# More fillers at the start, constants behind the embedding, and a second mixture in 64x64 products

## The chip, the cores and the metric

The kernel runs on the 8 cores of one Trainium2 chip as the same program on every core; each core computes two of sixteen images. The metric is the device time of the slowest core in microseconds. Before the change it is 130.41 us, the median of 3 runs (130.19 to 131.41).

## The reference

`x` holds 16 images of 3x96x96. Everything is in float32.

```python
h = patches(x) @ W.T                      # 36 tokens of 768 features -> 192
h = h + linear_attention(layernorm(h))    # 12 heads of 16, gelu on q and on k'v, output product
h = h + mixture0(layernorm(h))            # 16 experts + a shared one, 192 -> 128 -> 192, 4 of 16 per token
h = h + relative_attention_and_ffn(layernorm(h))   # 8 heads of 64, position weights w_pos, ffn 192 -> 384 -> 192
h = h + attention_and_mixture1(layernorm(h))

# the end of the last line, of which the change touches a part:
logits = xn2 @ w_gate                     # 8 experts
top_vals, top_idx = top_k(logits, 2)
gates_full = scatter(softmax(top_vals))   # tokens x 8
for w1, bb1, w2, bb2, g in experts:       # w1: 192 x 768, w2: 768 x 192
    hid = gelu(xn2 @ w1 + bb1)
    acc = acc + g[:, None] * (hid @ w2 + bb2)
return x + acc
```

## The kernel before

Each core keeps its two images as 72 columns (T = 72: 2 images of 36 tokens) where features lie on the partitions, and as two slots of 64 rows where tokens do. Products go through eight banks of PSUM. A table (`psum_uses`) gives each product its bank and its turn in it; `fill` waits until a bank is free, `full` says that it is written, `read` waits for that, `free` gives it back, `await_read_out` waits until somebody has read it. Nothing is scheduled by a planner: each engine has its instructions in the order in which the code writes them, so a wait of one instruction holds up all behind it on its engine.

**Fillers.** `keep_warm(key, what)` (L346 to L351) issues `WARM[what]` products of a 128x128 matrix of ones with itself into a bank that is not yet in use. They compute nothing that is read.

**The start.** SyncE's queue loads the embedding's operands in three pieces of two chunks each (`embed0` to `embed2`, 320 KB each), then `wA` and all expert weights. ScalarE's queue loads `const` (identity, masks, norms' weights) and `pos`, then small biases. TensorE does 6 fillers, the six embedding products (L424) as their pieces land, then the four products of `pos` for the relative positions (`relw`, L430), which are wanted only in the third layer, then 3 fillers, and `scaled_columns(0)` (L365). That last one needs `diag`, which VectorE makes from the statistics of the embedding (L902 to L915) and from the identity in `const`. The first attention follows (L414, L408, L452, L464, L414), with fillers between, and the second norm: 8 fillers (`norm1`), L367 and L370. ScalarE copies `relw` out of its bank (L768), GpSimd multiplies it with a mask (L325).

**The second mixture** (from L672). The 192 features of a token do not fit the 128 rows of the array: `xA` holds the first 128, and `xR` the other 64, once on partitions 0 to 63 and once on partitions 64 to 127, each in a half of a block-diagonal matrix whose other half is zero. `hidden_pair` (L372 to L387) computes two groups of 128 hidden features in one go: per side of 64 output rows one product of `xR` with 144 columns (L379) gives the left-over part of both groups, and one product of `xA` with 72 columns each gives the rest (L382, L384). An expert has three such pairs (M1 = 6 groups). ScalarE applies gelu group by group (L876), VectorE multiplies the whole expert by its share (L1127), which comes as a row spread over all partitions by a product with ones (L695), and TensorE's `down1_` adds the expert's 768 features into `yT` (L683 and L686). TensorE's order is hidden 0, 1, 2, the shares, the routing weights' transpose (L698), hidden 3, then down e and hidden e+4 in turn. At the end VectorE copies `yT`, TensorE turns it back and adds it to the residual in `base` (L709, L710), and the two images' rows are copied to `acc` and stored by ScalarE and SyncE, one image each.

A float32 product stands in the trace as two weight loads and two matmuls: "x8" are four products.

## Time and profile before

| | |
|---|---|
| median of 3 runs | 130.41 us |
| the profiled execution | 130.6 us |
| its span on the slowest core (core 4), first to last instruction | 129.1 us |
| spans of the eight cores | 124.3 to 129.1 us |
| TensorE busy | 113.4 us, 88% of the span |
| VectorE, ScalarE, GpSimd busy | 45.4, 52.7, 12.8 us |
| share of TensorE in the chain that ended last | 75% |
| fillers (L351) | 226 matmuls, 36.5 us busy |

The chain of waits is followed back from the last instruction, so what stands in it set the end. Busy time of TensorE contains fillers and, where the clock is low, twice the time of the same work elsewhere: 88% doesn't say that the engine is at its peak. The mean time of one matmul of a shape tells the clock at which it ran. A row of a timeline gives the start of its first instruction, and the distance between two starts is what the work in between took; the second number of a row holds the latency of its last instruction as well.

### The profile page before, as it was taken

Reading aid. Unit: us, or ns where it says so; the run is one execution under the profiler, and the core shown is the slowest. Engines: PE = TensorE matmul, PEld = TensorE weight load, DVE = VectorE, ACT = ScalarE, POOL = GpSimd, SP = SyncE. Lnnn points to the kernel's source line nnn. Section 1 sums busy time; section 2 is a strip of 40 time slices with the busy share of each in tenths; the row PEclk is TensorE's granted clock in tenths of the full one; section 3 lists DMA queues with packets and bytes.
Section 4 is the critical chain, followed back from the end, with each engine's and each line's share of the span. In section 5 each row is a group of like instructions: output and inputs, shape, how many; then the busy total and the mean of one; then the engine's idle time right before and its main releaser. Section 6 shows DMA issues by size and latency. Waiting matters only on the chain.

```text
span 129.1 us, 3605 instructions; the slowest of 8 cores (124.3 to 129.1 us)
## 1 busy us (share of the span) xinstructions
PE 113.4 (88%) x1356; PEld 104.7 (81%) x1356; DVE 45.4 (35%) x149; ACT 52.7 (41%) x155; POOL 12.8 (10%) x23
## 2 busy tenths in 40 slices
PE   5369989999991999989699899987999999999980
PEld 5257988999991779979699789976988797999970
DVE  5601201124367156832204441233625555111311
ACT  0400261604698327051201525635624795465401
POOL 7920030000025013000000000002000000000000
PEclk9999999999999999999959999999999999999999
DMA  2999999999999999400223995000000000000000
GB/s 36 213 263 225 397 358 348 329 248 196 235 289 398 316 300 345 176 3 5 90 26 86 367 417 235 0 0 0 5 0 0 5 3 5 0 5 5 5 0 20
DMA packets 5482, 19.20 MB, mean 149 GB/s; under 512 B 1205, under 2 KB 1688, under 8 KB 5242
## 3 DMA queue, kind: packets, MB, share of 16 engines
q1 hardware_dynamic: 4872, 18.65, 46.9%
q10 hardware_dynamic: 594, 0.33, 1.2%
q8 instruction: 11, 0.18, 0.6%
q14 instruction: 5, 0.04, 0.1%
HBM read 18.63 MB, written 0.35 MB: 147 GB/s over the span
## 4 chain that ended last, share of the span: by engine, by line
PE 75%; DVE 8%; DMA 6%; issue 6%; ACT 2%; DVEq 1%; SPq 0%; ACTq 0%
PE bank L351 19%; PE bank L379 6%; DMA place_embed<-in_embed 6%; PE bank L683 5%; PE bank L414 5%; PE bank L497 4%; PE bank L408 4%; PE bank L382 3%; PE bank L384 3%; PE bank L424 2%; PE bank L686 2%; PE bank L403 2%; PE bank L365 2%; PE bank L430 1%; PE bank L587 1%
## 5 line engine op out<-in xcount | busy, mean ns | idle before, releaser
L351 PE MATMUL bank<-ones 128*128 128x128 f32 x226 | 36.5, 318 | 1.5 <-DVE ones L947 1.5
L351 PEld LDWEIGHTS bank<-ones 128*128 128x128 f32 x226 | 33.7, 228 | 2.1 <-issue 1.7
L728 ACT ACT_TABLE_LOAD x14 | 18.0, 1283 | 4.8 <-issue 4.5
L379 PE MATMUL bank<-xR,up 128*64 128x144 f32 x164 | 17.4, 289 | 0.0
L876 ACT ACTIVATE up<-bank,const 128x72 f32<-128x72 f32 x48 | 11.0, 327 | 7.2 <-PE bank L384 7.0
L382 PE MATMUL bank<-xA,up 128*64 128x72 f32 x164 | 12.2, 226 | 0.0
L384 PE MATMUL bank<-xA,up 128*64 128x72 f32 x164 | 12.2, 226 | 0.0
L382 PEld LDWEIGHTS bank<-xA,up 128*64 128x64 f32 x164 | 11.0, 137 | 0.0
L683 PE MATMUL bank<-up,down 128*64 128x72 f32 x192 | 9.3, 227 | 0.0
L379 PEld LDWEIGHTS bank<-xR,up 128*64 128x64 f32 x164 | 8.5, 137 | 1.0 <-issue 0.8
L1127 DVE TENSOR_TENSOR up<-up,bank 128x432 f32<-128x432 f32 x8 | 4.7, 602 | 12.1 <-ACT up L876 10.8
L384 PEld LDWEIGHTS bank<-xA,up 128*64 128x64 f32 x164 | 8.5, 137 | 0.0
L683 PEld LDWEIGHTS bank<-up,down 128*64 128x64 f32 x192 | 7.9, 137 | 0.2 <-issue 0.2
L797 ACT ACTIVATE place_hidden<-bank,const 128x72 f32<-128x72 f32 x17 | 6.2, 372 | 4.1 <-PE bank L384 4.1
L424 PE MATMUL bank<-place_embed 128*128 128x192 f32 x12 | 4.7, 561 | 3.1 <-DMA place_embed<-in_embed 3.1
L902 DVE BATCH_NORM_STATS2 stats<-bank 128x6 f32<-128x192 f32 x5 | 1.8, 366 | 15.1 <-PE bank L424 7.0
L686 PE MATMUL bank<-up,down 128*64 128x72 f32 x96 | 7.1, 226 | 0.0
L424 PEld LDWEIGHTS bank<-place_embed 128*128 128x128 f32 x12 | 3.4, 325 | 4.1 <-issue 4.1
L331 POOL TENSOR_TENSOR place_act<-place_hidden 128x216 f32<-128x216 f32 (+1 forms) x6 | 3.7, 617 | 29.2 <-ACT place_hidden L798 29.2
L497 PE MATMUL bank<-down,place_act 128*128 128x192 f32 x32 | 6.1, 335 | 0.2 <-ACT acc L805 0.2
L798 ACT ACTIVATE place_hidden<-bank,const 128x72 f32<-128x72 f32 x17 | 6.3, 379 | 0.0
L747 ACT ACTIVATE std<-mv,eps 128x1 f32<-128x1 f32 x3 | 0.9, 295 | 12.5 <-DVE mv L903 12.5
(217 smaller groups left out, 155.5 us busy)
## 6 DMA issues: line engine op xcount, KB each, us to landing
up<-in_up SPq DMA_DIRECT2D x13, 576.0 KB, 14.9
down<-in_down SPq DMA_DIRECT2D x8, 576.0 KB, 24.1
down<-in_down SPq DMA_DIRECT2D x1, 1632.0 KB, 21.6
wB<-in_wB SPq DMA_DIRECT2D x1, 1344.0 KB
place_embed<-in_embed SPq DMA_DIRECT2D x3, 320.0 KB, 7.5
wA<-in_wA SPq DMA_DIRECT2D x1, 576.0 KB
wC<-in_wC SPq DMA_DIRECT2D x1, 576.0 KB
up<-in_up SPq DMA_DIRECT2D x1, 384.0 KB, 16.0
```

Source lines behind the costliest of these rows:

```text
L351: mm(b[:, 0:128], ones[:, :], ones[:, :], start=True, stop=True)
L379: mm(b[r, at:at + 2 * T].rearrange("p (k i t) -> p k i t", k=2, t=TOK), wr[:, r], blocks, start=first, stop=False, skip_group_check=True)
L382: mm(by_image(b[r, at:at + T]), wa[:, r], x, start=False, stop=False, skip_group_check=True)
L384: ins = mm(by_image(b[r, at + T:at + 2 * T]), wb[:, r], x, start=False, stop=last, skip_group_check=True)
L414: last = mm(o[:, 0:n], src[0:rows, c, :], w[0:rows, c, at:at + n], start=start and c == 0, stop=c == 1)
L424: last = mm(b[:, 0:D], embed[:, k, 0:ROWS], embed[:, k, ROWS:], start=k == 0, stop=k == KC - 1)
L497: full(mm(b[:, 0:D], a0[:, e, :], down0[:, e, :], start=True, stop=True), key)
L683: mm(y[r, 0:T], down1[:, e, k, r], hg[:, e, k, :], start=e == 0 and k == 0, stop=False, skip_group_check=True)
L686: last = mm(y[r, T:2 * T], down1[:, e, k, 128:D], hg[:, e, k, :], start=False, stop=e == E1 - 1 and k >= M1 - 2, skip_group_check=True)
L728: activation(warm[:, warmed[0]:warmed[0] + 1], ones[:, 0:1], f)
L798: last = activation(g0[:, g % 2, i], x[:, i, 1], ACT.Identity, bias=bias[:, 1:2])
L876: last = activation(hg[:, e, m], b[:, m * T:(m + 1) * T], ACT.Gelu, bias=c_("up1_bias")[:, e * M1 + m:e * M1 + m + 1])
```

## The change

At the start, 12 fillers instead of 6 stand ahead of the embedding, and 3 new ones ahead of its last piece. `const` and `pos` move from ScalarE's queue to SyncE's, behind the embedding (`const`, `wA`, `pos`). The products of `pos` move from behind the embedding to the end of the first attention, ahead of the 8 fillers of the second norm; ScalarE's copy of them moves as well.

In the second mixture `hidden1` takes two experts at a time and two banks. The left-over features are no longer multiplied in a block-diagonal matrix of 144 columns: for each side of output rows and for each half of the array's rows there is a product of 64 rows, 64 output rows and 72 columns. The groups of one parity go to one bank, those of the other to the other. The shares of seven experts come in one product of 504 columns. The eighth expert is not multiplied by its share ahead of its down product: its down product is made token by token (L741 of the changed kernel) into a bank of its own, half of it ahead of the last products into `base` and half behind them, and VectorE scales it by the routing weight and adds `base`, which ScalarE has copied. Both stores then wait for that one instruction.

```diff
-WARM = {"start": 6, "norm0": 3, ...
+WARM = {"start": 12, "embed": 3, "norm0": 3, ...
@@ SyncE
                 load(sp, f"embed{i}", embed[:, k:k + n], a["embed"][:, k:k + n])
+            load(sp, "const", const[:, :], a["const"])
             load(sp, "wA", wA[0:C], a["wA"])
+            load(sp, "pos", pos[:, :], a["pos"])
@@ TensorE, start
+            spare = fill(pe, ("xT", 0, 0))
             for i, (k0, n) in enumerate(EMBED_LOADS):
+                if i == len(EMBED_LOADS) - 1:
+                    for _ in range(WARM["embed"]):
+                        mm(spare[:, 0:128], ones[:, :], ones[:, :], start=True, stop=True)
                 loaded(pe, f"embed{i}")
...
-            loaded(pe, "pos")
-            b = fill(pe, ("relw",))
-            for m in range(4):
-                last = mm(b[:, m * REL:(m + 1) * REL], pos[:, REL + m * 128:REL + (m + 1) * 128], pos[:, 0:REL],
-                          start=True, stop=True)
-            full(last, ("relw",))
             keep_warm(("xT", 0, 0), "norm0")
+            loaded(pe, "const")
             scaled_columns(0)
@@ TensorE, behind the first attention's output product: the block removed above, ahead of
             keep_warm(("xT", 1, 0), "norm1")
@@ TensorE, second mixture
-            def hidden1(e):
-                loaded(pe, f"up1_{e}")
-                b = fill(pe, ("hid1", e))
-                for q in range(M1 // 2):
-                    w = [up1[:, e, i * 128:(i + 1) * 128] for i in (2 * q, 2 * q + 1, M1 + q)]
-                    last = hidden_pair(b, 2 * q * T, q == 0, q == M1 // 2 - 1, *w, 1)
-                full(last, ("hid1", e))
+            def hidden1(pair):
+                b = [fill(pe, ("hid1", pair, k)) for k in range(2)]
+                for at, e in enumerate((2 * pair, 2 * pair + 1)):
+                    loaded(pe, f"up1_{e}")
+                    for q in range(M1 // 2):
+                        o = (3 * at + q) * T
+                        for k in range(2):
+                            for r in sides:
+                                w = (M1 + q) * 128 + r.start
+                                mm(by_image(b[k][r, o:o + T]), up1[sides[k], e, w:w + 64], real(xR[sides[k], 1, k]),
+                                   start=at == 0 and q == 0, stop=False, skip_group_check=True)
+                for k in range(2):
+                    for at, e in enumerate((2 * pair, 2 * pair + 1)):
+                        for q in range(M1 // 2):
+                            o, w = (3 * at + q) * T, (2 * q + k) * 128
+                            for r in sides:
+                                last = mm(by_image(b[k][r, o:o + T]), up1[:, e, w + r.start:w + r.stop], real(xA[:, 1]),
+                                          start=False, stop=at == 1 and q == M1 // 2 - 1, skip_group_check=True)
+                    full(last, ("hid1", pair, k))
...
+            hidden1(0)
+            hidden1(1)
             b = fill(pe, ("wT", 1))
+            pe.wait_ge(sem("routed"), 2)
             full(nc.tensor.transpose(b[0:E1, 0:ROWS], w_route[1][:, :], ident), ("wT", 1))
+            b = fill(pe, ("share",))
+            pe.wait_ge(sem("share_ready"), 1)
+            full(mm(b[:, 0:(E1 - 1) * T], ones[:, :], share_in[:, 0:E1 - 1].rearrange("p e t -> p (e t)"),
+                    start=True, stop=True), ("share",))
...
+            for pair in range(E1 // 2 - 1):
+                down1_(2 * pair)
+                down1_(2 * pair + 1)
+                if pair + 2 < E1 // 2:
+                    hidden1(pair + 2)
+            full(down1_(E1 - 2), ("yT",))
+            b = fill(pe, ("last",))
+            loaded(pe, f"down1_{E1 - 1}")
+            await_read_out(pe, ("hid1", E1 // 2 - 1, 1))
+            for m in range(M1):
+                if m == M1 // 2:
+                    await_read_out(pe, ("yT",))
+                    mm(base[:, 0:128], yT[:, 0, :], ident, start=False, stop=False)
+                    full(mm(base[:, 128:D], yT[:, 1, :], fold[:, :], start=False, stop=True), ("base", 1))
+                for i in range(IMG):
+                    last = mm(b[i * SLOT:i * SLOT + TOK, 0:D], hg[:, E1 - 1, m, i * TOK:(i + 1) * TOK],
+                              down1[:, E1 - 1, m, :], start=m == 0, stop=m == M1 - 1, skip_group_check=True)
+            full(last, ("last",))
@@ VectorE, the end
-            b = read(dve, ("base", 1))
-            nc.vector.tensor_copy(acc[0:SLOT, :], b[0:SLOT, 0:D]).then_inc(sem("result0_ready"), 1)
+            await_read_out(dve, ("base", 1))
+            b = read(dve, ("last",))
+            stt(acc[:, :], b[:, 0:D], w_route[1][:, E1 - 1:E1], acc_odd[:, :], ALU.mult, ALU.add)\
+                .then_inc(sem("result_ready"), 1)
```

TensorE's order at the start, before (one row is one or several products; `bank` is a bank of PSUM, `place_embed` the embedding's operands):

```order
L351 MATMUL bank<-ones 128x128 x5
L424 MATMUL bank<-place_embed 128x192 [waits embed0_loaded]
L424 MATMUL bank<-place_embed 128x192
L424 MATMUL bank<-place_embed 128x192 [waits embed1_loaded]
L424 MATMUL bank<-place_embed 128x192
L424 MATMUL bank<-place_embed 128x192 [waits embed2_loaded]
L424 MATMUL bank<-place_embed 128x192
L430 MATMUL bank<-pos 128x71 [waits pos_loaded]
L430 MATMUL bank<-pos 128x71 x3
L351 MATMUL bank<-ones 128x128 x3
L365 MATMUL bank<-diag,xc 96x72 [waits diag_done]
```

And of the change:

```order
L350 MATMUL bank<-ones 128x128 x11
L427 MATMUL bank<-place_embed 128x192 [waits embed0_loaded]
L427 MATMUL bank<-place_embed 128x192
L427 MATMUL bank<-place_embed 128x192 [waits embed1_loaded]
L427 MATMUL bank<-place_embed 128x192
L424 MATMUL bank<-ones 128x128 x3
L427 MATMUL bank<-place_embed 128x192 [waits embed2_loaded]
L427 MATMUL bank<-place_embed 128x192
L350 MATMUL bank<-ones 128x128 x3
L364 MATMUL bank<-diag,xc 96x72 [waits const_loaded,diag_done]
```

The products of `pos` are gone from between the embedding and L364 (L365 before), which now waits for `const` too. They stand at L474, here with TensorE's end of the first attention in the changed kernel:

```order
L413 MATMUL bank<-wA,oT 128x192 [waits bank_free1,bank_free2]
L413 MATMUL bank<-wA,oT 128x192
L474 MATMUL bank<-pos 128x71 [waits pos_loaded,bank_free7]
L474 MATMUL bank<-pos 128x71 x3
L350 MATMUL bank<-ones 128x128 [waits bank_free1]
L350 MATMUL bank<-ones 128x128 x7
L366 MATMUL bank<-diag,xc 128x72 [waits diag_done,bank_free1]
```

What moved there: four products stand between the attention's last product and the fillers, where none stood.

TensorE in the second mixture, from the third expert's hidden products to the first down product, before:

```order
L379 MATMUL bank<-xR,up 64x144 [waits up1_2_loaded,bank_free4]
...
L695 MATMUL bank<-up,ones 128x288 [waits share_ready,bank_free2]
L695 MATMUL bank<-up,ones 128x288 [waits share_ready,bank_free1]
L698 MATMUL bank<-const,w_route 8x128 [waits bank_free0]
L379 MATMUL bank<-xR,up 64x144 [waits bank_free5,up1_3_loaded,bank_free6]
...
L702 MATMUL bank<-bd,wT 128x192 [waits bank_free0]
L683 MATMUL bank<-up,down 64x72 [waits down1_0_loaded,act1_ready]
```

And of the change, from the first pair of experts:

```order
L687 MATMUL bank<-xR,up 64x72 [waits bank_free6,bank_free7,up1_0_loaded]
L687 MATMUL bank<-xR,up 64x72 x11
L687 MATMUL bank<-xR,up 64x72 [waits up1_1_loaded]
...
L694 MATMUL bank<-xA,up 64x72 x24
L687 MATMUL bank<-xR,up 64x72 [waits bank_free4,bank_free0,up1_2_loaded]
...
L687 MATMUL bank<-xR,up 64x72 [waits up1_3_loaded]
...
L718 MATMUL bank<-const,w_route 8x128 [waits bank_free5,routed]
L721 MATMUL bank<-up,ones 128x504 [waits bank_free2,share_ready]
L725 MATMUL bank<-bd,wT 128x192 [waits bank_free5]
L707 MATMUL bank<-up,down 64x72 [waits down1_0_loaded,act1_ready]
```

Four experts' hidden products now stand ahead of the shares, where three stood, and none is left between the shares and the first down product.

## Rows read from the trace of the kernel before

**Rows 1.** Spans and mean granted clock of cores, the slowest one.

```profile
core 4: 129.1 us, clock 0.987
```

**Rows 2.** Core 0 by windows: us, busy PE, PEld, DVE, ACT, POOL, clock, DMA, GB/s.

```profile
5.70:9.10 3.40, 1.18 (x6) 0.62 (x4) 0.00 (x0) 0.00 (x0) 1.44 (x3) 1.00 0.99 253
9.10:29.60 20.50, 19.84 (x87) 18.70 (x88) 4.14 (x15) 6.13 (x15) 1.45 (x2) 0.50 1.02 307
```

**Rows 3.** Core 4, groups by line: fillers from 5 to 30 us, from 31.9 to 61.

```profile
L351 PE MATMUL bank<-ones 128*128 128x128 f32 x29 | 7.6, 435 | 0.0
...
L351 PE MATMUL bank<-ones 128*128 128x128 f32 x36 | 4.7, 279 | 0.0
```

**Rows 4.** Core 4, the chain that ended last: start us, us, what.

```profile
9.10 3.05 PE bank L424 x8
12.16 1.91 PE bank L430 x8
...
27.11 1.28 PE bank L414 x4
28.39 2.90 PE bank L351 x16
...
95.94 0.85 PE bank L414 x4
...
101.79 0.40 PE bank L379 x4
```

**Rows 5.** Core 4, timeline of the first norm: start us, us, engine, line, work.

```profile
12.26 0.36 DVE L902 BATCH_NORM_STATS2 stats<-bank 128x6 f32<-128x192 f32 x1 [6.95 <-PE bank L424]
...
13.67 0.26 DVE L915 TENSOR_SCALAR diag<-const,rstd 128x72 f32<-128x72 f32 x1
...
15.44 0.81 PE L365 MATMUL bank<-diag,xc 128*96 128x72 f32 x4
```

**Rows 6.** Core 4, timeline: first attention's masked product, second norm.

```profile
22.79 0.62 DVE L965 TENSOR_TENSOR place_attn<-place_attn,const 96x192 f32<-96x192 f32 x2 [2.70 <-ACT place_attn L776]
...
24.72 1.39 PE L464 MATMUL bank<-place_attn 96*96 96x36 f32 x8
...
29.91 0.26 DVE L915 TENSOR_SCALAR diag<-const,rstd 128x72 f32<-128x72 f32 x1
...
31.13 0.34 PE L367 MATMUL bank<-diag,xc 128*128 128x72 f32 x2
31.40 0.35 PE L370 MATMUL bank<-diag,xc 128*64 128x72 f32 x4
```

**Rows 7.** Core 4, DMA issues on ScalarE's queue: KB, us to landing.

```profile
const<-in_const ACTq DMA_DIRECT2D x1, 159.0 KB, 5.8
pos<-in_pos ACTq DMA_DIRECT2D x1, 72.9 KB, 7.0
```

**Rows 8.** Core 4, timeline of the second mixture: gelu, shares, down, hidden.

```profile
103.60 4.28 ACT L876 ACTIVATE up<-bank,const 128x72 f32<-128x72 f32 x18
...
106.33 1.24 PE L695 MATMUL bank<-up,ones 128*128 128x288 f32 x4
...
109.76 0.47 PE L683 MATMUL bank<-up,down 128*64 128x72 f32 x8
...
110.19 0.42 PE L683 MATMUL bank<-up,down 128*64 128x72 f32 x8
...
110.44 0.30 PE L686 MATMUL bank<-up,down 128*64 128x72 f32 x4
...
110.94 0.42 PE L379 MATMUL bank<-xR,up 128*64 128x144 f32 x4
...
111.18 0.30 PE L382 MATMUL bank<-xA,up 128*64 128x72 f32 x4
```

**Rows 9.** Core 4, timeline of the end: last sum turned back, result ready.

```profile
125.03 0.31 DVE L1132 COPY place_embed<-bank 128x144 f32<-128x144 f32 x1 [2.22 <-PE bank L686]
...
126.58 0.35 DVE L1134 COPY acc<-bank 64x192 f32<-64x192 f32 x1 [1.24 <-PE bank L710]
```

More of the change, by code:

```diff
@@ L470, in _ @@
             full(token_major(bank[uses[("h", 1)][0]], oT[:, 0], wA, PROJ0, D, True, start=False), ("h", 1))
+            loaded(pe, "pos")
+            b = fill(pe, ("relw",))
+            for m in range(4):
+                last = mm(b[:, m * REL:(m + 1) * REL], pos[:, REL + m * 128:REL + (m + 1) * 128], pos[:, 0:REL],
+                          start=True, stop=True)
+            full(last, ("relw",))
             keep_warm(("xT", 1, 0), "norm1")
@@ L692, in _ @@
-            for s in range(2):
-                pe.wait_ge(sem("share_ready"), s + 1)
-                b = fill(pe, ("share", s))
-                full(mm(b[:, 0:4 * T], ones[:, :], share_in[:, 4 * s:4 * s + 4].rearrange("p e t -> p (e t)"),
-                        start=True, stop=True), ("share", s))
+            hidden1(0)
+            hidden1(1)
             b = fill(pe, ("wT", 1))
+            pe.wait_ge(sem("routed"), 2)
             full(nc.tensor.transpose(b[0:E1, 0:ROWS], w_route[1][:, :], ident), ("wT", 1))
+            b = fill(pe, ("share",))
@@ L707, in _ @@
-            full(last, ("yT",))
-            await_read_out(pe, ("yT",))
-            mm(base[:, 0:128], yT[:, 0, :], ident, start=False, stop=False)
-            full(mm(base[:, 128:D], yT[:, 1, :], fold[:, :], start=False, stop=True), ("base", 1))
+            for pair in range(E1 // 2 - 1):
[5 more added lines that the diff above has]
+            b = fill(pe, ("last",))
@@ L714, in _ @@
             activation = nc.scalar.activation
-            load(act, "const", const[:, :], a["const"])
-            load(act, "pos", pos[:, :], a["pos"])
             load(act, "wA", wA[C:C + 1, 1, PROJ0:], a["wA_bias"])
@@ L783, in _ @@
             columns(1)
+            b = read(act, ("relw",))
+            free(activation(relw[:, :, :].rearrange("p m r -> p (m r)"), b[:, 0:4 * REL], ACT.Copy), ("relw",))
             warm_up(ACT.Exp)
```

80 lines of the change are left out of this document (41 added, 39 removed), and 2 rows, old and new, of the table order.

## The prediction, made before the changed kernel ran

> **What bounds the kernel now.** I read the spans first: core 4 is the slowest with 129.1 us [rows 1]. The profiled execution took 130.6 us, so 1.5 us lie around the span, and it stands 0.2 us over the median of the runs shown (130.41). Against that execution the sum below is made.
>
> Then the clock. Core 4's fillers take 435 ns each up to 30 us and 279 ns behind it [rows 3]. The mean holds a latency; by the chain, 16 of them took 2.90 us [rows 4], 181 ns from start to start with the last few already quick. A row of another core says what this is: core 0 was granted 1.00 from 5.7 to 9.1 us and 0.50 from 9.1 to 29.6 [rows 2]. These are the levels of 2.4 and 1.2 GHz. Core 0 had the full clock after its first fillers and the first embedding products, did 6 matmuls in the 3.4 us in which it had it, since it waited for the embedding's loads, and lost it for 20 us, though PE was busy in 19.84 of 20.50 us there. Core 4 never had it before 30.5 us: about that time 16 fillers in a row stood in the queue. So some 20 us of the first attention run at half the clock, and the chain shows that TensorE's own work sets the end there: 3.05 us of the embedding's last two pieces from 9.10 on, 1.91 us of `pos` products, then one PE item after another [rows 4].
>
> Then the last stage, from 101.79 [rows 4] to 126.93 us [rows 9]. An expert's down products and the next expert's hidden products follow each other without a gap: eight matmuls of L683 fill 0.25 us (110.19 to 110.44), four of L379 0.24 us (110.94 to 111.18) [rows 8]. ScalarE did the first three experts' gelu in 4.28 us [rows 8], 1.43 us each, against 2.6 us that TensorE takes per expert (1.47 up: three times L379's 0.24 and two more like 0.125; 1.12 down: three times 0.25 and 0.125). TensorE bounds it, and a tail follows: VectorE's copy at 125.03, the result at 126.93 [rows 9].
>
> **The change part by part.**
>
> *Loads.* The embedding's 960 KB had 232 KB of `const` and `pos` beside them [rows 7]. Without these the last piece should land up to a fifth earlier; it was used from the middle of 9.10 to 12.15 on [rows 4], and since `wA` takes part of the place I take 1.2 us (bounds 0 and 1.9). `const` now lands behind it: 159 KB at the 253 GB/s of core 0's window [rows 2] are 0.6 us, and TensorE's last two embedding products take 0.8 us or, at the low clock, 1.5 (3.05 us are four of them) [rows 4], so `const` is hidden or costs 0.3. `wA` comes no later than before. Two issues more on SyncE delay the expert weights' issue by 0.9 us; the first of these weights is wanted 15 us later: nothing. If that cover went, TensorE would wait at most those 0.9 us. Statistics start 1.6 us earlier, with half a microsecond from the embedding products where the clock is full.
>
> *`pos` products out of the way.* `diag` was made from 12.26 to 13.93, but its user started at 15.44 [rows 5], because 1.91 us of `pos` and the fillers stood ahead of it. Now only 3 fillers do, at most 1.3 us, under VectorE's 1.67. That is 1.5 us less. Together L365's successor starts 3.1 us earlier.
>
> *Where they go.* Behind the first attention they stand ahead of 8 fillers, which already outlast VectorE: `diag` ready at 30.17, L367 at 31.13 [rows 6]. At the low clock the whole 1.9 us is on the path. At the full clock `pos` takes 0.9 and the fillers 1.8, 2.7 us against the 3.0 of today: a gain of 0.3. ScalarE's and GpSimd's part of it lies beside TensorE's routing and hidden products of the first mixture: nothing, and about a microsecond if that cover were gone.
>
> *The clock.* From L365 to L367 lie 15.7 us [rows 5, 6]. What would the full clock give? The output product of four matmuls took 1.28 us at the low clock and 0.85 in the third attention [rows 4]: 0.43, and three times that for the eight of the first products with their longer stream, 1.24. The products of 72 and 96 columns lose half of their 0.16 us each, 0.6 + 0.3 + 0.55. The masked product waited for 1.3 us behind fillers after VectorE was done (23.41 to 24.72) [rows 6]: 1.2. Other fillers and L365: 0.9. Sum 5.2 us, and 5.5 with the second norm. With the 3.1 us the front would shrink by 8.6. Twelve fillers take 5.3 us without a gap where six took 2.9, and run into the first embedding piece, so I expect nearly every core to reach the full clock by 8 us. Keeping it is the question: the waits for the second and third piece are still there, with only 3 fillers ahead of the third. I expect several cores to keep it and the slowest of eight to fall back for a while. **For the slowest core I take a front gain of 4.4 us**: 3.1, and 1.3 for a quarter of the 5.2, bounds 1.2 (low clock throughout, 3.1 less 1.9) and 8.6.
>
> The Trainium skill ("TensorE: Matmul & The Clock Gate", HAM oscillation) says that a wait for DMA between bursts of matmuls brings the half clock back. By that rule core 0's loss stays; it agrees with core 0's 5.7 to 9.1 us.
>
> *64x64 products.* Per pair of groups the left-over part takes 0.24 us now. Rows show two products side by side at once (L683's 72 columns: eight matmuls in 0.25 us, where each is a stream of about 0.06) [rows 8], none shows four. If four run at once it is 8 matmuls in 0.125 us, a gain of 0.12 x 24 = 2.9 us. The change of the array's shape costs: L367's two matmuls and the step to L370 took 0.27 us, 0.14 more than their streams [rows 6]. Eight changes at 0.12 are 1.0.
>
> *Order.* Four experts' hidden products (1.5 less 0.37 each, and four changes) take 5.0 us from 101.8: 106.8. Transpose and shares 1.3 (four matmuls took 1.24 [rows 8]): 108.1. VectorE's 0.6 and its waits: first down product at 108.95, an idle TensorE for 0.5, against 109.76 now [rows 8]. Then seven experts down at 1.12 and two pairs at 2.6: 122.05, against 124.8, just ahead of VectorE's 125.03 [rows 9]. ScalarE's last expert is done by 121: hidden.
>
> *End.* The eighth expert's down products are 24 matmuls of 192 columns, two at once, 1.0 us per half. The first half covers VectorE's copy; last products into `base` at 123.8, second half 124.9, the result at 125.4 where it was 126.93. So the tail gives back 1.3 of 2.8. **Second mixture: 1.5 us faster**; the bounds are in cases 3 and 5.
>
> Sum: 130.6 - 4.4 - 1.5 = **124.7 us**; against the median of the runs it would be 0.2 less.
>
> **The rivals.** About 1% can be told from no change.
>
> 1. *Every core keeps the full clock*: 130.6 - 8.6 - 1.5 = 120.5. For it: twelve fillers plus three. Against it: core 0. Chance 0.21.
> 2. *The slowest core has the low clock nearly throughout*, and `pos` costs 1.9: 130.6 - 1.2 - 1.5 = 127.9. For it: PE busy 19.84 of 20.50 us didn't raise it [rows 2]. Chance 0.14.
> 3. *Not four at once*: eight matmuls at the 31 ns of L683 are 0.25 us, no gain, the eight changes are paid and the start is later by 1.5: 1.5 slower instead of faster, 127.7. Chance 0.13. The Trainium skill (same page, Back-to-back issue gap) has a floor of about 25 ns from start to start; by it eight would be 0.2 us and the kernel at 126.5, an estimate from that page; no row here shows less than the 31.
> 4. *Two and three together*: 130.9. Chance 0.04.
> 5. *Slower*: the two halves of the array's rows don't overlap at all, so each of the eight matmuls takes its 0.06 us alone, 0.5 us per group pair: 9 us more than with four at once, 130.6 - 4.4 + 7.5 = 133.7. It decides from 0.37 us on, where the mixture loses what the front gains. Against it: column halves overlap well. Chance 0.05.
>
> My own forecast has 0.43. **How the numbers follow**: the range 120.2 to 128.2 leaves out cases 4 and 5 and the edge of case 1. Faster by over 1%: 0.91; within 1%: 0.04; slower: 0.05.
>
> **What would show it.** Fillers of about 275 ns from 5 to 8 us on; a granted clock of 1.00 then 0.50 on the slowest core would show the fall. L364 at about 12.3 us. L687's eight matmuls from start to start 0.125 us (right), 0.25 (case 3), 0.5 (case 5). L707 first at about 7 us behind the first L687, VectorE's last instruction about 23.5 us behind it. I am wrong if the slowest core has the full clock from 8 us on, or if L687 takes over 0.2 us.

## The result, and the profile after

The changed kernel took 130.94, 125.19, 131.20 and 129.74 us beside 130.3 us for the kernel before (130.11 to 131.41), and 124.03 us in one more execution. The median of the first four, 130.34, is that of the kernel before. The comparison leaves out executions in which a die shows a lower clock, which here is mostly the kernel's own spread, as the experiments show, and so keeps only 125.19 and 124.03: ratio 0.957 (interval 0.946 to 0.968), faster. Run once more, beside a later group of experiments, it took 126.94 to 129.71 us, ratio 0.982 (0.971 to 0.994). The nine executions have a median of 128.25 us. So the change is worth 4% when no core does badly, and 1.5 to 2% in the median. The profiled execution, to which the prediction's 124.7 answers, took 125.19 us.

Spans and mean granted clock of the cores in it (core 4 was the slowest before [rows 1]):

```profile
core 2: 120.4 us, clock 1.000
core 3: 123.6 us, clock 0.945
core 6: 123.2 us, clock 0.945
core 7: 120.9 us, clock 0.986
```

Six cores end at 119.6 to 121.5 us, and two, 3 and 6, at 123.2 and 123.6. Core 3 by windows (us, then busy PE, PEld, DVE, ACT, POOL, then clock, DMA share, GB/s), which answers to core 0's of before [rows 2]:

```profile
4.30:7.60 3.30, 2.85 (x22) 2.59 (x21) 0.96 (x4) 0.69 (x2) 2.72 (x4) 1.00 1.03 210
...
12.10:14.50 2.40, 1.85 (x12) 1.77 (x13) 0.23 (x1) 1.85 (x4) 0.00 (x0) 1.00 1.00 371
14.50:28.20 13.70, 13.70 (x67) 12.74 (x66) 2.56 (x9) 3.25 (x9) 0.00 (x0) 0.50 1.03 314
28.20:60.00 31.80, 28.40 (x354) 26.11 (x352) 15.15 (x57) 16.12 (x52) 5.63 (x8) 1.00 0.81 248
```

The full clock (2.4 GHz) came at 4.3 us, while the twelve fillers were still running: their matmuls start 0.21 us apart up to there and 0.11 behind it. On all eight cores this step comes between 4.3 and 7.2 us. Core 3 kept the full clock through the whole embedding, lost it at 14.5 and had it back at 28.2. Core 6 lost it from 14.2 to 27.8, core 0 from 13.1 to 20.0, and the other five kept it here.

The granted clock has to be read with care. It shows no low clock ahead of a core's first recorded change. Core 4 of before, in the stretch in which its fillers took 435 ns instead of 279 [rows 3]:

```profile
9.10:29.60 20.50, 20.02 (x85) 18.56 (x86) 3.69 (x13) 5.80 (x14) 1.45 (x2) 1.00 1.02 313
```

So its mean of 0.987 [rows 1] hides some 20 us at the low clock, and the means of before can't be set beside those of the change. Core 3's timeline of the first norm (start us, us, engine, line, work; in brackets the idle time before it and who ended it), beside [rows 5]:

```profile
7.56 0.83 PE L424 MATMUL bank<-ones 128*128 128x128 f32 x6
9.36 0.89 PE L427 MATMUL bank<-place_embed 128*128 128x192 f32 x4 [0.96 <-DMA place_embed<-in_embed]
...
10.08 0.83 PE L350 MATMUL bank<-ones 128*128 128x128 f32 x6
10.35 0.36 DVE L939 BATCH_NORM_STATS2 stats<-bank 128x6 f32<-128x192 f32 x1 [5.04 <-PE bank L427]
...
11.76 0.26 DVE L952 TENSOR_SCALAR diag<-const,rstd 128x72 f32<-128x72 f32 x1
...
12.16 0.53 PE L364 MATMUL bank<-diag,xc 128*96 128x72 f32 x4 [1.25 <-DVE diag L952]
...
13.18 1.57 PE L413 MATMUL bank<-wA,xT 96*128 96x192 f32 x8 [0.48 <-DVE xT L976]
```

The statistics start 1.9 us earlier than before, L364 3.3 us earlier. TensorE waits there for VectorE, 1.25 us for `diag` and 0.48 for `xT`: at the full clock three fillers are over too soon. But such waits don't take the clock each time. Core 2 had longer ones and kept it:

```profile
12.79 0.53 PE L364 MATMUL bank<-diag,xc 128*96 128x72 f32 x4 [1.57 <-DVE diag L952]
14.21 1.54 PE L413 MATMUL bank<-wA,xT 96*128 96x192 f32 x8 [0.90 <-DMA wA<-in_wA]
```

On every core L364 stands at 11.2 to 12.8 us, and on six L366 follows at 22.4 to 24.7 us, where L367 stood at 31.13 on core 4 [rows 6]. On cores 3 and 6 it is at 28.58 and 28.16.

The second mixture on core 3, beside [rows 8, 9]:

```profile
97.39 0.98 PE L687 MATMUL bank<-xR,up 64*64 64x72 f32 x48
...
98.30 1.72 PE L694 MATMUL bank<-xA,up 128*64 128x72 f32 x48
...
99.95 1.19 PE L687 MATMUL bank<-xR,up 64*64 64x72 f32 x48
...
102.73 0.27 PE L718 MATMUL bank<-const,w_route 128*8 128x128 f32 x1
...
104.77 0.47 PE L707 MATMUL bank<-up,down 128*64 128x72 f32 x8 [0.19 <-DVE up L1166]
...
118.41 0.31 DVE L1173 COPY place_embed<-bank 128x144 f32<-128x144 f32 x1 [1.93 <-PE bank L710]
...
121.09 0.42 DVE L1176 SCALAR_TENSOR_TENSOR acc<-bank,w_route,acc_odd 128x192 f32<-128x192 f32 x1 [2.37 <-PE bank L741]
```

The 48 matmuls of the quarter products of a pair of experts and the step to L694 take 0.91 us (97.39 to 98.30). Eight of them start within 0.125 us, four about 7 ns apart each time, which makes 0.75 us for 48; the rest is the step. The first L707 comes 7.4 us behind the first L687, VectorE's last instruction 23.7 us behind it. From the first L687 to the end of the span are 26.2 us, against 27.3 before.

**Where the difference comes from.** Core 3 against core 4 of before, 5.5 us of span: 2.55 us up to the second norm's L366, 1.1 in the second mixture, and 1.8 between the two. The last isn't a gain that the change was built for: core 4 of before had the low clock once more from 64.7 to 68.1 us, and core 3 did not have it again up to the second mixture.

### The profile page after: what moved, and what is told of

It is laid out like the page before. It is cut to its first block, busy times and chain, and to the rows that moved or that the text cites. A ratio compares the mean times of both kernels' runs of the same rounds, so it can differ in the third digit from the quotient of the medians.

```text
span 123.6 us, 3805 instructions; the slowest of 8 cores (119.6 to 123.6 us)
## 1 busy us (share of the span) xinstructions
PE 109.2 (88%) x1456; PEld 99.0 (80%) x1456; DVE 44.0 (36%) x147; ACT 52.6 (43%) x155; POOL 12.9 (10%) x23
## 4 chain that ended last, share of the span: by engine, by line
PE 68%; DVE 11%; DMA 8%; issue 6%; ACT 2%; DVEq 1%; SPq 1%; ACTq 0%
PE bank L350 15%; DMA place_embed<-in_embed 6%; PE bank L694 5%; PE bank L707 4%; PE bank L503 4%; PE bank L407 4%; PE bank L413 4%; PE bank L687 3%; DMA rels<-rel_by_distance 2%; PE bank L402 2%; PE bank L710 2%; PE bank L364 2%; PE bank L741 2%; PE bank L474 2%; PE bank L593 1%
## 5 line engine op out<-in xcount | busy, mean ns | idle before, releaser
L350 PE MATMUL bank<-ones 128*128 128x128 f32 x238 | 36.0, 305 | 1.5 <-DVE ones L984 1.5
L350 PEld LDWEIGHTS bank<-ones 128*128 128x128 f32 x238 | 33.1, 215 | 2.1 <-issue 1.7
L707 PE MATMUL bank<-up,down 128*64 128x72 f32 x168 | 8.1, 226 | 0.2 <-DVE up L1166 0.2
L1166 DVE TENSOR_TENSOR up<-up,bank 128x432 f32<-128x432 f32 x7 | 4.0, 601 | 10.9 <-ACT up L910 8.5
L707 PEld LDWEIGHTS bank<-up,down 128*64 128x64 f32 x168 | 7.1, 137 | 0.5 <-issue 0.5
L378 PE MATMUL bank<-xR,up 128*64 128x144 f32 x68 | 7.3, 290 | 0.0
L694 PE MATMUL bank<-xA,up 128*64 128x72 f32 x192 | 6.9, 228 | 0.0
L694 PEld LDWEIGHTS bank<-xA,up 128*64 128x64 f32 x192 | 6.3, 137 | 0.3
L710 PE MATMUL bank<-up,down 128*64 128x72 f32 x84 | 6.4, 226 | 0.0
L503 PEld LDWEIGHTS bank<-down,place_act 128*128 128x128 f32 x32 | 5.1, 189 | 0.7 <-issue 0.5
L381 PE MATMUL bank<-xA,up 128*64 128x72 f32 x68 | 5.1, 226 | 0.0
L383 PE MATMUL bank<-xA,up 128*64 128x72 f32 x68 | 5.1, 226 | 0.0
L381 PEld LDWEIGHTS bank<-xA,up 128*64 128x64 f32 x68 | 4.6, 137 | 0.0
L710 PEld LDWEIGHTS bank<-up,down 128*64 128x64 f32 x84 | 4.5, 137 | 0.0
```

The lines of the kernel that those rows point to most:

```text
L350: mm(b[:, 0:128], ones[:, :], ones[:, :], start=True, stop=True)
L378: mm(b[r, at:at + 2 * T].rearrange("p (k i t) -> p k i t", k=2, t=TOK), wr[:, r], blocks, start=first, stop=False, skip_group_check=True)
L381: mm(by_image(b[r, at:at + T]), wa[:, r], x, start=False, stop=False, skip_group_check=True)
L383: ins = mm(by_image(b[r, at + T:at + 2 * T]), wb[:, r], x, start=False, stop=last, skip_group_check=True)
L503: full(mm(b[:, 0:D], a0[:, e, :], down0[:, e, :], start=True, stop=True), key)
L694: last = mm(by_image(b[k][r, o:o + T]), up1[:, e, w + r.start:w + r.stop], real(xA[:, 1]), start=False, stop=at == 1 and q == M1 // 2 - 1, ...
```

## The experiments

Each group of runs had the kernel before beside it, with a median of 130.80 us for e1 to e4, 129.75 for e5 to e8 and 130.22 for e9 to e12. So times of different groups can be compared to about a microsecond only.

Theory A was that the mixture's part holds on every core (1.1 to 1.6 us) and that the front's part is a matter of one place: most cores keep the clock, and those that wait for VectorE around L364 at the wrong moment lose it for 7 to 17 us, which the slowest of eight then sets. Rival B was that it is the waits for the embedding's pieces, as the prediction had it. Rival C was that the spread is a disturbance from outside.

**The start alone, and the mixture alone.** The first has all edits of the start and of `pos`, and the second mixture as it was; the second the reverse.

```diff
 # e1: the kernel before, with the start of the change
-WARM = {"start": 6, "norm0": 3, ...
+WARM = {"start": 12, "embed": 3, "norm0": 3, ...
 # e2: the change, with the start, the loads and the place of pos as before
-WARM = {"start": 12, "embed": 3, "norm0": 3, ...
+WARM = {"start": 6, "norm0": 3, ...
```

> The start as in the change (12 and 3 fillers, const and pos behind the embedding, the products of pos behind the first attention), the second mixture as before. Theory: the mixture is worth 1.2 us (26.2 us from its first hidden product to the last instruction against 27.3), so this kernel is 1.2 us slower than the changed one, with the same spread: 126.4 us where no core loses the clock for long, 131 to 132 where one does. Its cores show the clock at 1.00 from 4 to 7 us on, and fall to 0.50 at 13 to 15 us on some cores. Rival: the mixture was worth nothing and the front all, then it equals the changed kernel, 125 us.

> The start as before, the second mixture as in the change. Theory: 1.2 us faster than before, 129.2 us, and the mixture takes 25.9 to 26.2 us on every core where it took 27.3 to 27.6, whatever the clock did at the start. Rival (the mixture's smaller work only pays since its weights or its clock come otherwise after a faster start): no difference to before, 130.3.

The start alone: 125.63 to 132.74 us, median 129.77 of ten, ratio 0.998 (0.991 to 1.004). The mixture alone: 127.96, 128.46 and 129.46, ratio 0.988 (0.979 to 0.997) for these three; a fourth execution took 137.52, with core 6 at a mean clock of 0.794. From the first hidden product to the end of the span the latter takes 25.7 to 25.9 us on all eight cores, against 27.3 to 27.6 before: at least 1.6 us, on every core. The start brings L366 from 28 to 32 us down to 21.6 to 22.8 on four cores; on the four others it stands at 25.3 to 30.4, and the slowest gains next to nothing. Mixture alone on core 0:

```profile
96.37 0.98 PE L680 MATMUL bank<-xR,up 64*64 64x72 f32 x48
97.28 1.72 PE L687 MATMUL bank<-xA,up 128*64 128x72 f32 x48
98.93 0.98 PE L680 MATMUL bank<-xR,up 64*64 64x72 f32 x48
99.84 1.72 PE L687 MATMUL bank<-xA,up 128*64 128x72 f32 x48
```

A pair of experts takes 2.56 us, each time. In the full change it is sometimes 0.2 to 0.3 more (L687 1.19 or 1.28 instead of 0.98), and what the profile shows of it as idle time it puts down to "issue".

**Fillers where TensorE waits for VectorE** (ten instead of three at the first norm).

```diff
-WARM = {"start": 12, "embed": 3, "norm0": 3, ...
+WARM = {"start": 12, "embed": 3, "norm0": 8, "columns0": 2, ...
@@ TensorE, first norm
             scaled_columns(0)
+            keep_warm(("k0",), "columns0")
             loaded(pe, "wA")
```

> The changed kernel with 8 fillers instead of 3 in the first norm, and 2 new ones behind the scaled columns, so that TensorE has no gap from 9.4 to 13.2 us. Theory (the clock falls at 13 to 15 us on three of eight cores because TensorE idles 1.25 us for diag and 0.5 for the columns right before): no core falls there, the second norm starts by 24 us on all cores instead of 28.6 on the slowest, and the kernel takes 121 to 123.5 us with no run over 126. Rival (the fall comes from the waits for the embedding's pieces, 8.3 to 9.4 us, or the fillers there are too few): as many cores fall as in the changed kernel, 125 to 131 us. Second rival (a core with the low clock pays 1.7 us more for the longer fillers): runs with such a core are at 132.

**Six fillers again, and none ahead of the last piece.**

```diff
-WARM = {"start": 12, "embed": 3, "norm0": 3, ...
+WARM = {"start": 6, "embed": 0, "norm0": 3, ...
```

> The changed kernel with 6 fillers ahead of the embedding and none inside it, as before. Theory (the 12 fillers bring every core's clock up by 7.5 us): with 6, more than half of the cores are at 0.50 until 20 us or later, the second norm starts at 27 to 31 us on most cores, and the kernel takes 127.5 to 129.5 us: only the loads' order and the moved products, less their 1.9 us at the low clock, and the mixture's 1.2 are left. Rival (earlier loads and the moved products are what gained): within 1 us of the changed kernel's 125.

With seven more fillers the kernel takes 123.26 to 124.30 us, ratio 0.952 (0.945 to 0.958), four executions within 1.04 us, where the change alone spreads over 7. With six at the start, and none inside the embedding, the changed kernel takes 128.49 to 132.30. Core 3 of the first, timeline and windows:

```profile
7.72 0.89 PE L427 MATMUL bank<-place_embed 128*128 128x192 f32 x4 [1.15 <-DMA place_embed<-in_embed]
...
10.27 1.95 PE L350 MATMUL bank<-ones 128*128 128x128 f32 x16
12.41 0.53 PE L364 MATMUL bank<-diag,xc 128*96 128x72 f32 x4 [0.19 <-DVE diag L953]
...
13.42 1.54 PE L413 MATMUL bank<-wA,xT 96*128 96x192 f32 x8
```

```profile
12.10:14.50 2.40, 2.21 (x17) 1.97 (x16) 0.39 (x2) 1.76 (x4) 0.00 (x0) 1.00 1.01 380
14.50:22.80 8.30, 8.30 (x71) 7.53 (x70) 2.56 (x9) 3.38 (x10) 0.00 (x0) 1.00 1.04 348
35.40:42.20 6.80, 6.80 (x30) 5.37 (x27) 1.58 (x4) 1.71 (x7) 0.64 (x1) 0.50 1.01 318
```

The wait for the embedding's piece is still there, 1.15 us, and the clock survives it on all eight cores; L366 stands at 21.7 to 23.4 us on all. That is against rival B, and for theory A. The clock records of all runs say it more strongly. In the four profiled executions with three fillers at the first norm (the change, e1, e10, e12) 18 of 32 cores lost the clock between 12.4 and 14.9 us. In the five with ten there and without the products of `pos` in front (e3, e6, e7, e8, e9) none of 40 did. On this core L364 is no earlier than without the fillers (12.41 against 12.16): they buy the clock, not the time of the wait. With six fillers at the start, core 6 of that kernel had the low clock up to 30.8 us and L366 at 31.09, as before the change; four of its eight cores had L366 at 27.2 us or later. That shows what the fillers ahead of the embedding are for, but its time doesn't stand apart from the changed kernel's own spread, the twelve and the three were not tried apart, and six at the start with ten at the norm was not run. The last window shows what is left: other falls later, here from 35.4 to 42.2 us.

**The rest of the start, edit by edit,** all on the kernel with the seven fillers (123.9 us):

```diff
 # e5: pos products and ScalarE's copy behind the embedding again; pos still loaded behind wA
 # e11: as e5, and
-            load(sp, "wA", wA[0:C], a["wA"])
             load(sp, "pos", pos[:, :], a["pos"])
+            load(sp, "wA", wA[0:C], a["wA"])
 # e6: const and pos on ScalarE's queue again
-            load(sp, "const", const[:, :], a["const"])
-            load(sp, "pos", pos[:, :], a["pos"])
+            load(act, "const", const[:, :], a["const"])
+            load(act, "pos", pos[:, :], a["pos"])
```

> The kernel with the ten fillers at the first norm (123.9 us), but with the products of `pos` and ScalarE's copy of them back behind the embedding. If the move of the products is worth what the prediction took (1.5 us at the first norm less what they cost where they go), L364 comes later: by their 0.9 us at the full clock (1.9 at the low one) less what VectorE's 1.67 us of statistics cover, and with 8 fillers beside them, about 0.9 us; it also waits for `pos`, which lands behind wA now, another 0.5 to 1.5 us, and a wait of TensorE there may bring the low clock back: 124.7 to 126.5. If VectorE and the fillers cover the products: 123.9, the same as with the move.

> The kernel with the ten fillers at the first norm and the `pos` products behind the embedding, as in the run that took 130.6 us, but with `pos` loaded ahead of `wA`. That run waited 3.5 us for `pos` and lost the clock at 12 to 14 us. If the wait was the whole cause, `pos` lands now 0.3 us behind `const`, the clock stays, L364 starts at 12.5 to 13 us where it was 11.2 to 12.6 without these products, and the time is 124 to 125.5. If the place of the products itself is what costs (0.9 us and a gap), 126 or more.

> The kernel with the ten fillers at the first norm, but `const` and `pos` loaded by ScalarE's queue again, beside the embedding. If the transfers share the bandwidth, the embedding's last piece lands 0.5 to 1.2 us later (232 KB beside 960), and L364 with it, and more if the longer wait costs the clock: 124.4 to 125.5 and L364 at 11.7 to 13. Rival: the embedding's pieces are bound by something else than the bandwidth; then L364 stays at 11.2 and the time at 123.9.

The products of `pos` in front, loaded behind `wA`: 128.03 to 132.22 us, median 130.6. That is 4 us beyond what I expected of it: TensorE waited 3.46 us for `pos` on core 3 (from 9.5 to 12.99), every core lost the clock at 12 to 14.5 us, and L364 came at 16.3 to 19.1. Loaded ahead of `wA`: 124.21 to 128.71, median 126.96. L364 then stands at 12.7 to 13.8 us on six cores, about 1.3 later than without these products, and on two at 14.7 and 16.0. From L364 to L366, where the products are gone, it saves 0.86 us at the full clock (12.65 to 22.24 on core 3, against 12.41 to 22.86). Core 0 of it:

```profile
9.05 0.89 PE L427 MATMUL bank<-place_embed 128*128 128x192 f32 x4 [1.30 <-DMA place_embed<-in_embed]
10.86 1.61 PE L435 MATMUL bank<-pos 32*128 32x71 f32 x8 [0.91 <-DMA pos<-in_pos]
12.40 3.78 PE L350 MATMUL bank<-ones 128*128 128x128 f32 x16
15.97 0.81 PE L364 MATMUL bank<-diag,xc 128*96 128x72 f32 x4
```

Here the clock is lost at 11.2 us, behind waits of 1.30 and 0.91 us, and then eight fillers take 3.78 us and stand in L364's way. The waits alone don't decide it, as core 5 of the next kernel shows. So moving the products is worth 1.3 less 0.86 us where the clock stays, and takes away a wait that costs up to 3 us more at L364 when it goes.

`const` and `pos` on ScalarE's queue: 126.04 to 130.68, median 127.14, and L364 at 11.8 to 14.4 us. Of core 5, where it is 14.39 and where the clock is kept until 58.9 us:

```profile
8.26 0.89 PE L425 MATMUL bank<-place_embed 128*128 128x192 f32 x4 [1.31 <-DMA place_embed<-in_embed]
10.12 0.89 PE L425 MATMUL bank<-place_embed 128*128 128x192 f32 x4 [0.98 <-DMA place_embed<-in_embed]
11.58 0.89 PE L425 MATMUL bank<-place_embed 128*128 128x192 f32 x4
```

The last piece is used at 11.58 here, where the kernel it is compared with has it at 8.2 to 9.8: the transfers share the bandwidth. L364's median over the cores is 13.3 us against 12.2, so the loads are worth 1.1 us on a middling core and 2 on a late one. That isn't all of the 3.2 us by which the kernel gets longer. The slowest core of each profiled execution, core 3 both times, has L366 1.85 us later (24.71 against 22.86) and VectorE's addition of the relative positions 3.7 us later (65.47 against 61.78), behind a wait of 6.58 us for their transfer: the other 1.8 us come on the way there, and the run doesn't say why.

**The two later waits.** The seven fillers left falls at 32 to 42 and at 54 to 62 us, each about where TensorE waits: for the routing weights (2.23 us idle ahead of L510) and for the scores' operand (1.13 us ahead of L566). The traces suggest it, so I filled both.

```diff
-"norm1": 8,
+"norm1": 8, "route0": 9, "k1": 4,
+            keep_warm(("wT", 0), "route0")
             b = fill(pe, ("wT", 0))
...
+            keep_warm(("s1",), "k1")
             b = fill(pe, ("s1",))
```

> The kernel with the ten fillers at the first norm, and nine more fillers ahead of the first mixture's routing weights (where TensorE waits 2.2 us for VectorE) and four ahead of the third attention's scores (where it waits 1.1 us for ScalarE). If these two waits are what takes the clock at 32 to 42 and at 54 to 62 us, every core has 1.00 from its rise on and the stretch from the second norm to the second mixture takes 68.5 us on all cores where it took up to 73.4: 121 to 122.5 us, and little spread between executions. If the clock falls for another reason, or the fillers come late into the work's way, it stays at 123.9 or gets up to 1 us longer.

122.23 to 123.05 us, ratio 0.942 (0.935 to 0.949), and the spans of the profiled execution:

```profile
core 0: 120.6 us, clock 1.000
...
core 3: 117.2 us, clock 1.000
core 4: 119.4 us, clock 1.000
```

The clock does what the theory says: 0.997 to 1.000 on every core of this execution, 0.984 and up in the others. The time fell less surely, as this ratio's interval touches that of the kernel with seven fillers (0.945 to 0.958). The stretch from the second norm to the second mixture is not 68.5 us, though, but 69.3 on core 3 and 70.9 to 71.7 on the others. At the full clock something else holds seven cores up.

**What holds them up.** Core 1 of this kernel, the relative positions on their way through memory (SPq rows are DMA issues), and `p`, VectorE's addition of them, with what it waits for:

```profile
53.01 0.85 SPq L297 DMA_DIRECT2D rel_by_distance<-place_attn  x2
56.63 0.81 SPq L263 DMA_DIRECT2D rels<-rel_by_distance  x2
...
60.45 0.46 DVE L1113 TENSOR_TENSOR p<-bank,rels 128x288 f32<-128x288 f32 x1 [6.51 <-DMA rels<-rel_by_distance]
```

From the store's issue to that of the load which waits for it are 3.6 us here, and 1.9 on core 3 (52.66 to 54.57), whose queue was emptier: from 52 to 54 us 241 GB/s ran on core 1 and 106 on core 3. In the changed kernel itself this is so already: on core 1 the wait is 7.24 us and `p` starts at 60.48. The test is to have less in the queue.

```diff
-EARLY_EXPERTS = 5
+EARLY_EXPERTS = 4
 # e9: on the kernel with all gaps filled; e10: on the changed kernel
```

> The kernel with the gaps filled, but with four experts' weights of the second mixture loaded ahead of the relative positions' way through memory and four behind it, where it was five and three. The theory from the traces: with the clock kept, TensorE reaches the third attention while the fifth expert's 1152 KB are still under way; `rel_by_distance`, issued at 52.8 us, lies in memory only at 57.6, where it takes 2 us on an empty queue, and VectorE's addition of `rels` starts at 60.3 to 60.9 us on seven of eight cores, whenever their first norm was. With 1152 KB fewer in the queue it should start at 58 to 58.5 on all cores and the kernel take 120 to 120.8 us. Rival: the transfer is slow for another reason (its small pieces, or other cores' traffic): the same 122.4. Against both: if the weights of expert 4 now come too late for its hidden products, it gets slower, which the profile would show as a wait of L690 for a DMA.

> The changed kernel with four experts' weights ahead of the relative positions instead of five, and nothing else. On the cores that keep the clock VectorE's addition of `rels` moves from 60.4 to about 58 us and they end 2 us sooner, at 118 to 119; but the slowest core, which had the low clock up to 28 us, starts its relative positions at 58.0 us, when the queue is empty anyway: 125 as before, within 0.5 us of the changed kernel, and a wider spread between cores. If the slowest core gains too (123), the transfers hold up more than I think.

> The changed kernel once more, beside the runs of this call. Its executions gave 125.2 to 131.2 us. If it is a matter of which core loses the clock behind the first norm's wait, they spread again, 124 to 131, where the kernels with filled gaps stay within 1 us; if the spread was a disturbance of that time, all are within 1 us of 125.

Core 1 with all gaps filled and four experts early:

```profile
52.27 0.86 SPq L297 DMA_DIRECT2D rel_by_distance<-place_attn  x2
54.44 0.81 SPq L263 DMA_DIRECT2D rels<-rel_by_distance  x2
...
57.58 0.46 DVE L1113 TENSOR_TENSOR p<-bank,rels 128x288 f32<-128x288 f32 x1 [4.39 <-DMA rels<-rel_by_distance]
```

On five of eight cores `p` moves to 57.6 to 59.6 us, on two it stays at 60.2 and 60.4, and the spans of seven cores are 117.1 to 119.4 us, where all eight had 117.2 to 120.6. The executions took 120.62, 122.04, 123.78 and 125.74 us, ratio 0.934 (0.918 to 0.949): 120.62 is the fastest of all that ran, but in two of four one or two cores fell behind (core 6 of the profiled one stood 1.21 us at L378 for "issue" and had the low clock from 21.4 to 24.9 and from 38.5 to 41.9 us). The intervals of the two kernels overlap, so that the time of the whole gets better isn't shown. That the fifth expert's weights held up the transfer is shown on the five cores.

On the changed kernel alone it moves the same thing without a gain, as expected: the four cores that keep the clock at the first norm have `p` at 57.8 to 59.7 and end at 117.4 to 121.0 (118 to 119 was expected), the slowest two have it at 66.4 and 68.9, and the time is 126.97 to 129.86 us, the same as the changed kernel beside it, 126.94 to 129.71.

In that last run the changed kernel's slow executions can be read. Its core 1:

```profile
core 1: 128.2 us, clock 0.907
```

```profile
7.60:13.80 6.20, 3.64 (x26) 3.21 (x25) 1.58 (x6) 1.36 (x4) 0.31 (x1) 1.00 0.99 257
13.80:30.80 17.00, 17.00 (x78) 16.00 (x77) 2.56 (x9) 4.48 (x11) 0.00 (x0) 0.50 1.02 315
```

The same picture as core 3 above: waits of 1.26 and 0.48 us at L364 and L413, and the clock gone right behind them, here for 17 us, with PE busy throughout. L366 comes at 30.54, hardly before the 31.13 of the kernel before [rows 6]. In this execution seven of the eight cores lost the clock at the first norm. Rival C, a disturbance from outside, doesn't fit: beside the same repeats of the kernel before, e1, with the same start, spread from 125.63 to 132.74 us while the kernel with seven more fillers stayed within 1.04, and in a later group the changed kernel was at 126.94 to 129.71 again. Filling the gap doesn't take away every spread, though: with it filled, e9 in the same later group took 120.62 to 125.74.

**Quarter products against halves of the array,** on the kernel with ten fillers at the first norm.

```diff
-                                mm(by_image(b[k][r, o:o + T]), up1[sides[k], e, w:w + 64], real(xR[sides[k], 1, k]),
+                                mm(by_image(b[k][r, o:o + T]), up1[:, e, w:w + 64], real(xR[:, 1, k]),
```

> The kernel with the ten fillers at the first norm, but the left-over features of the second mixture as products of all 128 rows (with the zero half of xR) by 64 output rows and 72 columns: as many products, into the same banks in the same order, two side by side at most, and no change of the array's shape. If four 64x64 products run at once, 48 matmuls take 1.5 us here instead of 0.76: 0.74 x 4 = 3.0 us more, less the shape changes (eight at 0.12 = 1.0) = +2.0: about 125.9. If the gain in the change came from the order (first down products sooner, tail in two halves) and not from the quarter products, no difference beyond 0.5 us: 123.9.

Core 0 of it:

```profile
94.55 1.72 PE L688 MATMUL bank<-xR,up 128*64 128x72 f32 x48
96.10 1.67 PE L695 MATMUL bank<-xA,up 128*64 128x72 f32 x48
97.60 1.67 PE L688 MATMUL bank<-xR,up 128*64 128x72 f32 x48
```

A pair takes 3.05 us instead of 2.56: 0.49 each, 2.0 for four. The last stage takes 27.6 to 27.9 us on all cores, 1.9 to 2.0 more than the 25.7 of an undisturbed pass, and the time is 124.13 to 125.65 us against 123.26 to 124.30, in another group. The intervals of the two ratios overlap (0.945 to 0.968 and 0.945 to 0.958), so it is the stage that shows the 2 us, not the time; the kernel it is compared with has cores with up to 27.05 us there. This run has the new order, the shares in one product and the end in two halves, and its stage is as long as before the change (27.3 to 27.6). Its hidden products are no shorter either (3.05 us per pair, twice 1.47 before). So the order and the end bring a few tenths at most, and what the mixture gained is the quarter products.

## Why the prediction was right or wrong

**Right: the clock comes early.** Nearly every core was to have it by 8 us, and all eight had it by 7.2.

**Right: four at once.** Eight matmuls of quarter products take 0.125 us; 48 and one change of shape take 0.91. The cases at 0.25 and 0.5 us are out. The quarter products net of the changes of shape were to bring 2.9 less 1.0, and brought 2.0. With its two changes of shape a pair takes 2.56 us, 0.49 less than without them and with 0.75 us more of streams, so a change costs 0.13 us (0.12 predicted). The Trainium skill ("TensorE: Matmul & The Clock Gate", Back-to-back issue gap) states a floor of about 25 ns from start to start. It does not bound products in different quarters of the array: here a start comes every 16 ns in the mean.

**Nearly right: the mixture, 1.5 us.** It was 1.6 without disturbance and 1.1 on the profiled core. The first L707 came at 7.4 us (7.15 predicted), VectorE's last at 23.7 (23.5), and from L718 to L707 it took 2.04 us against 2.15. Of the 1.5 us forecast, the quarter products alone were 1.9, so order and end were to bring nothing beside them, and e8 bears that out within some tenths. What is missing on core 3 are the 0.5 us by which two of its pairs took longer, and for which the profile shows only "issue".

**Right: L364.** It came 3.3 us earlier (3.1 predicted), at 12.16 (12.3), and the loads alone were worth 1.1 on a middling core (1.2 predicted). The products of `pos`, where they went, were set at a gain of 0.3 at the full clock (2.7 us with the eight fillers, 3.0 before) and at 1.9 us lost at the low one. On core 2, at the full clock, both took 2.92 us (20.73 to 23.65), so the gain is next to nothing; on core 3, at the low one, 5.13 (23.45 to 28.58), 2.1 lost. Against not having them there, at the full clock, they cost 0.86 us (e11).

**Wrong: where the clock is lost.** The prediction feared for it at the embedding's pieces: "the waits for the second and third piece are still there, with only 3 fillers ahead of the third". They did no harm here; on core 3 the clock outlasted 0.45 and 0.96 us there, core 2 of e6 one of 1.78. It went at the norm. The step "now only 3 fillers do, at most 1.3 us, under VectorE's 1.67" counted fillers only as something in the way and missed what they covered: at the full clock they last 0.7 us and leave TensorE idle for 1.25 us and once more for 0.48, where it had `pos` products and slow fillers before. The Trainium skill (same page, HAM oscillation) has long waits for DMA that bring the half clock back. The kernel with `pos` in front and behind `wA` agrees with it: waits of 2.6 to 3.5 us for `pos`, and all eight cores lost the clock. The waits that the falls followed in the changed kernel were shorter: 1.25 us or a little more for VectorE, then 0.48 for VectorE or up to 0.98 for `wA`.

**Mis-sized: the front on the slowest core.** 4.4 us were forecast, 3.1 and a quarter of the clock's 5.2. On the profiled core it was 2.55. The total agreed with 124.7 (125.19) by luck, twice over: core 3 was spared the 1.8 us of core 4's later low clock, which no step of the prediction had, and the profiled execution was the fastest but one of nine. That L364 comes sooner is given back when the clock goes right behind it: core 3 took 16.4 us from L364 to L366, where core 4 took 15.7 from L365 to L367 [rows 5, 6]. In the executions from 126.9 us up the slowest core's mean clock is 0.894 to 0.946, and the one traced had L366 at 30.54: that is the second rival, 127.9, and the median of nine is 128.25. It had a chance of 0.14, and seven of the nine executions lie nearer to it than to 124.7. In those nine executions 25 of 72 cores have a mean clock under 0.95; with a third of the cores losing it for long, one of eight nearly always does.

**Not looked at: what a faster front runs into.** On the six cores other than 3 and 6, `p` starts at 60.2 to 61.1 us although L366 stood anywhere from 22.4 to 24.7, because the relative positions go through memory behind the weights of five experts (e9). The first rival, 120.5 with the clock on every core, took the rest of the kernel as unchanged; with the clock kept everywhere it gave 122.4, and once, with less in the queue, 120.6.

## What to carry to other kernels

Fillers that raise the clock shorten everything behind them, other fillers too, and so open waits that were covered: count each filler run again at the full clock against the engine it waits for. On eight cores the slowest counts, so a clock that falls on a third of the cores is nearly as bad as one that always falls; judge by the spans of all cores in several executions, not by the profiled one. When a front gets shorter by some microseconds, follow the transfers that were done in time before. And take a change of several parts apart: here the new order and end of the mixture came with the quarter products and brought next to nothing.

## What the runs showed of the hardware

- Four 64x64 products run side by side: eight matmuls of 72 columns in 0.125 us, against 0.25 for eight of 128x64. A change between the two shapes costs 0.13 us.
- The record of the granted clock shows no low clock ahead of its first change: 1.00 from 9.1 to 29.6 us on core 4 of before, while fillers took 435 ns instead of 279.
- The low clock lasts although TensorE is busy without a gap: 13.70 of 13.70 us on one core, 17.00 of 17.00 on another. Filling waits of 0.5 to 2.2 us with products of ones kept 2.4 GHz on all eight cores, but for short exceptions, to the end of the work.
- Waits of up to 1.78 us for the embedding's pieces did not take the clock, one of 1.31 and one of 0.98 close together among them, where 1.30 and 0.91, the second for `pos`, did once. Waits of 1.25 and 0.48 close together at the norm did on some cores and not on others. What decides between them stays open.
- Two stores to memory of 142 KB each were issued from 53.0 us on, and the load that waits for them 3.6 us later behind weight transfers, and 1.9 us later on an emptier queue.
- TensorE sometimes stands 0.2 to 1.2 us for "issue" in long rows of short products. It wasn't settled what it waits for.
